# An attention step with paired PSUM banks, whole-batch loops, a shorter inverse square root, and GpSimd folding the keys' squares

## The edit

1. PSUM is four pairs of banks. Evacuations of keys, queries, probabilities, output and values, and the normalisation of the output, are one instruction over two banks where there were two instructions.
2. Each transpose of 128x128 becomes two of 64 rows, one into each bank of the pair.
3. `sq` and `tmp` have four chunks each where they had two. VectorE sums the squares at the end of the step, ahead of Newton, in two instructions.
4. GpSimd adds the upper half of each key head's squares onto the lower half, and VectorE sums only the lower halves of the keys.
5. GpSimd writes `x_lo`, behind its four additions.
6. The inverse square root takes nine instructions, not twelve; a constant is folded into the tables.
7. The loop over a sequence has four tiles in its body on all engines but TensorE, which keeps two.

```diff
-        pu, pt, ps, px = bank[0:2], bank[2:4], bank[4:6], bank[6:8]
+        pu, pt, ps, px = (ctx.enter_context(nc.psum_tensor(f"p{name}", [P, 2, CW], F32)) for name in ("u", "t", "s", "x"))
...
         # GpSimd
+            def split_x(slot, t, l, pos):
+                at = slice(slot * P, (slot + 1) * P)
+                pool.wait_ge(xt_ready, t + l + 1)
+                pool.tensor_tensor(x_lo[:, at], xs_all[:, bass.ds(pos, P)], x_hi[:, at].bitcast(F32), ALU.subtract)\
+                    .then_inc(x_split, 1)
...
                         pool.wait_ge(u_read, t * QC + c + 1)
-                        pool.tensor_tensor(r, r, tmp[:, c % 2, :], ALU.add).then_inc(rope_done, 1)
+                        pool.tensor_tensor(r, r, tmp[:, c, :], ALU.add).then_inc(rope_done, 1)
+                        if c == 1:
+                            s = halves(flat2(sq[:, 0:2, :]))
+                            pool.tensor_tensor(s[:, :, 0, :], s[:, :, 0, :], s[:, :, 1, :], ALU.add).then_inc(sq_folded, 1)
+                    split_x(1 - j % 2, t + 1, l, next_tile(j, b))
                     pool.wait_ge(newton, (t + 1) * NEWTON)
...
         # TensorE
+            def transpose_halves(pair, tile_of, done):
+                for i in range(8):
+                    for g in range(2):
+                        rows = slice(g * HALF, (g + 1) * HALF)
+                        mm = nc.tensor.transpose(pair[:, g, i * HALF:(i + 1) * HALF], tile_of(i, rows), idn[rows, rows])
+                mm.then_inc(done, 1)
...
-                for c in cs:
-                    pe.wait_ge(norm_done, t * QC + c + 1)
-                    ...
-                    for i in range(4):
-                        mm = nc.tensor.transpose(pt[c % 2][:, i * P:(i + 1) * P],
-                                                 rt[:, j % 2, c, i * P:(i + 1) * P], idn[:, :])
-                    mm.then_inc(tr_done, 1)
+                pe.wait_ge(norm_done, t * QC + cs[-1] + 1)
+                apart(pe)
+                transpose_halves(pt, lambda i, rows: rt[rows, j % 2, cs[0] + i // 4, i % 4 * P:(i % 4 + 1) * P], tr_done)
...
         # ScalarE
+            def values(j):
+                act.activation(v[:, j % 2, :, :], pu[:, :, :], ACT.Copy).then_inc(v_evac, 1)
...
             def turned(j, t, cs):
-                for c in cs:
-                    act.wait_ge(tr_done, t * QC + c + 1)
-                    ...
+                g = cs[0] // 2
+                act.wait_ge(tr_done, t * 2 + g + 1)
+                dst = qT[:, j % 2, :, :] if g else kT[:, :, j % 2 * P:(j % 2 + 1) * P]
+                act.activation(dst.rearrange("p i (a t) -> p i a t", t=HALF), halves_of(pt), ACT.Copy).then_inc(qk_evac, 1)
...
         # VectorE
+            def sum_squares(j, t, part, g):
+                if g == 0 and (part != "first" or j > 0):
+                    dve.wait_ge(newton, t * NEWTON)
+                s = halves(flat2(sq[:, 0:2, :]))[:, :, 0, :] if g == 0 else heads8(flat2(sq[:, 2:4, :]))
+                if g == 0:
+                    dve.wait_ge(sq_folded, t + 1)
+                dve.tensor_reduce(flat2(ss[:, 2 * g:2 * g + 2, :]), s, AX_X, ALU.add).then_inc(ss_ready, 1)
...
-                step(dve.tensor_scalar(h, s, -0.5, None, ALU.mult))
-                for _ in range(NEWTON_STEPS):
-                    step(dve.tensor_tensor(a, y, h, ALU.mult))
-                    step(dve.tensor_tensor(a, a, y, ALU.mult))
-                    step(dve.scalar_tensor_tensor(out=y, in0=a, scalar=1.5, in1=y, op0=ALU.add, op1=ALU.mult))
+                step(dve.tensor_tensor(a, s, y, ALU.mult))
+                step(dve.tensor_tensor(a, a, y, ALU.mult))
+                step(dve.scalar_tensor_tensor(out=b, in0=a, scalar=-10.0 / 3.0, in1=a, op0=ALU.add, op1=ALU.mult))
+                step(dve.scalar_tensor_tensor(out=y, in0=b, scalar=5.0, in1=y, op0=ALU.add, op1=ALU.mult))
+                step(dve.tensor_tensor(a, s, y, ALU.mult))
+                step(dve.tensor_tensor(a, a, y, ALU.mult))
+                step(dve.scalar_tensor_tensor(out=y, in0=a, scalar=-64.0 / 3.0, in1=y, op0=ALU.add, op1=ALU.mult))
...
         # VectorE, attention_step
-                if has[0]:
-                    stage(j, t, l, b, h)
                 if has[2]:
                     maxima(at[2], t - 2)
                 if has[0]:
-                    rotate(j, t, part, (0, 1), h)
+                    rotate(j, t, part, (0, 1))
                 if has[4]:
                     dve.wait_ge(wo_done, t - 3)
-                    add_stream(px[0], (b - 1) * SKEW + h * (2 * P) + j * P, P, resid_done)
-                ...
-                elif has[0]:
-                    sum_squares(j, t, part, range(QC))
-                    rotate(j, t, part, (2, 3), h)
+                    add_stream(px[:, 0, :], (b - 1) * SKEW + j * P, P, resid_done)
+                if has[0]:
+                    rotate(j, t, part, (2, 3))
                 if has[3]:
                     normalise(at[3], t - 3, part == "first")
                 if has[0]:
+                    sum_squares(j, t, part, 0)
+                    sum_squares(j, t, part, 1)
                     inverse_norms(j, t)
```

More of the change, by code:

```diff
@@ L85, in build @@
         diag_lo = sb("diag_lo", [P, N], F32R)
-        sq = sb("sq", [P, 2, CW])
+        sq = sb("sq", [P, QC, CW])
         rt = sb("rt", [P, 2, QC, CW])
-        tmp = sb("tmp", [P, 2, CW])
+        tmp = sb("tmp", [P, QC, CW])
         ss = sb("ss", [P, QC, 8])
@@ L129, in build @@
         sm = sb("sm", [P, 4, NT])
-        bank = [ctx.enter_context(nc.psum_tensor(f"bank{i}", [P, CW], F32)) for i in range(8)]
-        pu, pt, ps, px = bank[0:2], bank[2:4], bank[4:6], bank[6:8]
+        pu, pt, ps, px = (ctx.enter_context(nc.psum_tensor(f"p{name}", [P, 2, CW], F32)) for name in ("u", "t", "s", "x"))
+        bank = [two[:, i, :] for two in (pu, pt, ps, px) for i in range(2)]
         in_load = sem("in_load")
@@ L180, in build @@
         ss_ready = sem("ss_ready")
+        sq_folded = sem("sq_folded")
         u_read = sem("u_read")
@@ L233, in halves, with table, flat2, halves_of @@
             return ap.rearrange("p (h a d) -> p h a d", a=2, d=DH // 2)
-        def table(k, j, h):
-            return tab[:, k, bass.ds(h * 2 + j, 1), :].to_broadcast([P, 8, DH])
+        def table(k, j):
+            return tab[:, k, j, :].unsqueeze(1).to_broadcast([P, 8, DH])
+        def flat2(ap):
+            return ap.rearrange("p a n -> p (a n)")
+        def halves_of(two):
+            return two[:, :, :].rearrange("p a (i t) -> p i a t", t=HALF)
         def per_head(ap):
@@ L262, in live, with layer_steps @@
             return [j < d for d in range(5)]
-        def layer_steps(eng, l, more, attend, feed, meet, split=None, before_norm=None, before_feed=None, drained=False):
+        def layer_steps(eng, l, more, attend, feed, meet, split=None, before_norm=None, before_feed=None, drained=False,
+                        short=False):
             for j in range(1, NT):
@@ L273, in layer_steps @@
             with eng.Fori(1, B) as b:
-                with eng.Fori(0, NT // 2) as h:
-                    for j in range(2):
-                        attend("loop", j, l * TPL + b * NT + h * 2, l, b, h)
+                if short:
+                    with eng.Fori(0, NT // 2) as h:
+                        for j in range(2):
+                            attend("loop", j, l * TPL + b * NT + h * 2, l, b, h)
+                else:
+                    for j in range(NT):
+                        attend("loop", j, l * TPL + b * NT, l, b, 0)
             n = l * B
@@ L466, in meet @@
             def meet(l, n):
+                split_x(0, l * TPL + TPL, l + 1, 0)
                 tables(l + 1)
@@ L472, in _ @@
                 split(0, c)
+            split_x(0, 0, 0, 0)
             layers(pool, attention_step, ffn_step, meet, split)
@@ L591, in project @@
                     elif part != "first" or j > 1:
-                        pe.wait_ge(v_evac, t * 2 - 3 + c)
-                    three_terms(pu[c % 2], j, c, u_done)
+                        pe.wait_ge(v_evac, t - 1)
+                    three_terms(c % 2, j, c, u_done)
             def project_values(j, t, turned_next):
@@ L616, in turn_probabilities @@
                 if part != "first":
[L617 to L623, removed]
+                    pe.wait_ge(on_done, t)
+                apart(pe)
+                transpose_halves(px, lambda i, rows: pr[rows, j % 2, i, :, :].rearrange("p a s -> p (a s)"), pt_done)
             def apply(j, t, pair, after_output, heads):
                 if heads[0] == 0:
-                    pe.wait_ge(pt_evac, t * 2 + 2)
+                    pe.wait_ge(pt_evac, t + 1)
                     if after_output:
@@ L648, in turn_output @@
                 if after_turn:
[L649 to L655, removed]
+                    pe.wait_ge(qk_evac, (t + 2) * 2 + 2)
+                pe.wait_ge(on_done, t + 1)
+                apart(pe)
```

(94 more changed lines are left out.)

80 lines of the change are left out of this document (34 added, 46 removed).

## The program it belongs to

```python
HEADS, DIM_HEAD, WINDOW, DEPTH, QK_SCALE = 16, 64, 32, 6, 8.0

def l2norm(t):
    return t / jnp.maximum(jnp.linalg.norm(t, axis=-1, keepdims=True), 1e-12)

def attn_layer(x, Wqkv, qs, ksc, Wo):
    q, k, v = jnp.split(x @ Wqkv, 3, -1)          # each 16 heads of 64
    q, k = l2norm(q) * qs, l2norm(k) * ksc
    q = q * cos * scale + rotate_half(q) * sin * scale
    k = k * cos * inv + rotate_half(k) * sin * inv
    out = local_attention(q, k, v)                # blocks of 32 queries on 64 keys, softmax
    return merge_heads(out) @ Wo

for i in range(DEPTH):
    x = attn_layer(shift_tokens(x), ...) + x
    x = ffn_layer(shift_tokens(x), ...) + x
```

## The kernel as it stood

| what | before |
|---|---|
| median of 3 runs | 3786.34 us |
| profiled execution, its time | 3784.48 us |
| profiled execution, its span | 3782.5 us |
| TensorE matmul busy (share of span) | 3308.6 us (87%) |
| VectorE busy | 2982.3 us (79%) |
| ScalarE busy | 2631.0 us (70%) |
| GpSimd busy | 2097.7 us (55%) |
| longest idle of VectorE | 189.5 us, before the rotation's first multiply, on ScalarE's squares |
| mean granted TensorE clock | 0.981 of full |

### Its profile

The page is one execution under the profiler, slowest core; times in us unless marked ns, Lnnn a source line. Parts: engine busy times, 40 slices in busy tenths (PEclk is TensorE's granted clock), DMA queues, the critical chain, the costliest instruction groups (busy, mean ns, idle before and its releaser), DMA issues. The chain is left out here.

```text
span 3782.5 us, 168005 instructions
## 1 busy us (share of the span) xinstructions
PE 3308.6 (87%) x64464; PEld 2545.8 (67%) x64464; DVE 2982.3 (79%) x6906; ACT 2631.0 (70%) x9425; POOL 2097.7 (55%) x1958
## 2 busy tenths in 40 slices
PE   7599998889999979999888999997999998999986
PEld 4477777567777657777657777765777765777774
DVE  4688887688888578888668888758888857888866
ACT  4477777377777557777647777746777755888863
POOL 1455555665555555555465555555555556555643
PEclk9799999999999999999999999999999999999998
DMA  1011111011111111111102111201111111111110
GB/s 62 18 51 50 50 50 51 31 52 50 50 50 50 42 38 52 50 50 50 59 16 53 50 50 50 56 25 50 50 50 50 50 50 32 51 50 53 53 37 22
DMA packets 109797, 175.28 MB, mean 46 GB/s; under 512 B 26160, under 2 KB 32432, under 8 KB 108848
## 3 DMA queue, kind: packets, MB, share of 16 engines
q1 hardware_dynamic: 109616, 172.88, 16.8%
HBM read 19.69 MB, written 2.10 MB: 6 GB/s over the span
## 5 line engine op out<-in xcount | busy, mean ns | idle before, releaser
L421 POOL TENSOR_TENSOR rt<-rt,tmp 128x512 f32<-128x512 f32 x768 | 971.7, 1286 | 736.4 <-DVE tmp L1033 736.0
L426 POOL TENSOR_TENSOR rt<-rt,rn 128x512 f32<-128x512 f32 x768 | 786.4, 1053 | 526.4 <-DVE rn L1062 526.4
L839 ACT ACTIVATE pr<-bank,mx 128x64 f32<-128x64 f32 x3072 | 913.7, 335 | 9.9 <-DVE mx L1068 9.8
L581 PE MATMUL bank<-w_hi,x_lo 128*128 128x512 f32 x1152 | 536.4, 466 | 321.1 <-DVE tmp L1033 208.4
L830 ACT ACTIVATE sq<-bank 128x512 f32<-128x512 f32 x768 | 451.7, 600 | 375.6 <-PE bank L583 303.6
L839 ACT ACTIVATION_READ_ACCUMULATOR pr<-bank,mx 128x1 f32 x3072 | 704.2, 230 | 0.0
L1032 DVE TENSOR_TENSOR rt<-bank,tab 128x512 f32<-128x512 f32 x768 | 526.8, 686 | 200.3 <-ACT sq L830 189.5
L581 PEld LDWEIGHTS bank<-w_hi,x_lo 128*128 128x128 f32 x1152 | 219.5, 191 | 499.1 <-DVE tmp L1033 332.9
L1033 DVE TENSOR_TENSOR tmp<-bank,tab 128x512 f32<-128x512 f32 x768 | 522.4, 680 | 0.0
L1042 DVE TENSOR_REDUCE ss<-sq 128x8 f32<-128x512 f32 x768 | 490.8, 680 | 33.4 <-ACT sq L830 15.4
L583 PE MATMUL bank<-w_hi,x_hi 128*128 128x512 f32 x1152 | 461.3, 400 | 0.0
(11 more groups left out here) (129 smaller groups left out, 6365.2 us busy)
## 6 DMA issues: line engine op xcount, KB each, us to landing
vw<-v SPq DMA_DIRECT2D x768, 64.0 KB
vw<-v SPq DMA_DIRECT2D x384, 128.0 KB
vwx<-v SPq DMA_DIRECT2D x384, 128.0 KB
w_in<-wqkv SPq DMA_DIRECT2D x6, 1536.0 KB, 6.1
wo_s<-wo SPq DMA_DIRECT2D x6, 512.0 KB, 7.3
out<-x SPq DMA_DIRECT2D x8, 256.0 KB, 2.3
w_s<-w SPq DMA_DIRECT2D x6, 341.0 KB, 3.0
w_s<-w SPq DMA_DIRECT2D x6, 192.0 KB, 2.8
```

Source lines behind the costliest of these rows:

```text
L421: pool.tensor_tensor(r, r, tmp[:, c % 2, :], ALU.add).then_inc(rope_done, 1)
L426: pool.tensor_tensor(r, r, per_head(rn[:, j % 2, c, :]), ALU.mult).then_inc(norm_done, 1)
L581: nc.tensor.matmul(bank_[:, :], lo, w_h, start=True, stop=False)
L839: e = act.activation(pr[:, j % 2, c, par, :], ps[par][:, c * SLOTS:(c + 1) * SLOTS], ACT.Exp, bias=mx[:, j % 2, par, c:c + 1], accum_out=r ...
```

## Forecast, written ahead of the run

It took a ring of waits through all engines, closed by VectorE, to set the 15.69 us attention step; with TensorE's 14.1 us left as period, 1.6 us less in 192 steps saves about 305 us: 3480 us, range 3370 to 3620.

## Timing with the edit

New time over old: 0.8995, so faster.

| what | before | after |
|---|---|---|
| median | 3788.64 us (3783.44 to 3792.15, 4 runs) | 3407.26 us (3404.66 to 3410.37, 4 runs) |
| ratio | | 0.8995, 95% interval 0.8979 to 0.901 |
| profiled execution: time, span | 3784.48, 3782.5 us | 3404.66, 3402.5 us |
| TensorE matmul busy | 3308.6 us (87%) | 3096.6 us (91%) |
| VectorE busy | 2982.3 us (79%) | 2574.3 us (76%) |

The change takes 381 us, a tenth. Nearly all of it lies in the attention stage. In layer 2 (layers are counted from 0), from VectorE's first reciprocal to the last, the stage took 472.3 us (1394.9 to 1867.3) before and 409.1 us (1259.0 to 1668.2) after, 63 us less. The six layers together took 2825.6 us before and 2453.8 after, 372 us less; another 6.5 us are saved ahead of the first reciprocal (191.4 and 184.9). The stage that follows in layer 2 took 129.0 us before and 130.4 after.

The account below looks back on a forecast made before the run.

Parts of the forecast that it names:

- the ring of waits: Attention step: no engine is full, and a ring through all four engines sets the 15.69 us period.
- only the attention steps change, the feed-forward stays: The change acts on 192 attention steps, about 3010 of 3782 us; the feed-forward keeps its time.
- the ring closes over VectorE's `x_lo`: Attention step: `x_lo` waits behind Newton, the projection for it, the squares for the projection; VectorE then idles 0.96 us.
- about 1.5 us of new idle time: VectorE, rotation 2 and 3 before the sums: waits for squares behind ScalarE's eight exponentials and the keys' evacuation.
- VectorE loses 2.1 us of work, 11.6 us remain: VectorE per step: loses `x_lo` (0.7 to 1.2 us), 0.67 us of sums and 0.68 us of Newton.
- GpSimd reaches 11 us: GpSimd per step: gains the fold and `x_lo`, about 1.7 us; fold ends some 3 us before VectorE wants it.
- half-height transposes cost about what whole ones do: TensorE: halves cost about what eight whole transposes do, 1.04 us, since halves lie in different rows and can overlap.
- TensorE's 14.1 us: Attention step after the change: TensorE's partly modelled work and the ring without `x_lo` give a 14.1 us period.
- The feared other way: Half transposes do not overlap, 0.13 us each: 4.2 us more, period 18.3 us, about 4290 us; chance of slower 0.09.
- the forecast of 3480 us: Whole kernel: predicted time 3480 us, range 3370 to 3620; chance of faster 0.88.
- 1.6 us off 192 steps: Attention stage: every one of 192 steps shortens by 1.6 us, about 305 us in all.

## Review

### Why the prediction was right, and where it was mis-sized

The main cause of the 381 us is that VectorE left the ring of waits that set the attention step, by two moves: the sums of squares went behind the last rotation, and `x_lo` went to GpSimd. In the kernel before, TensorE waited for VectorE in two places of each step, here in its timeline:

```profile
1510.94 0.49 PE L581 MATMUL bank<-w_hi,x_lo 128*128 128x512 f32 x1 [0.50 <-DVE x_lo L1018]
...
1520.06 0.50 PE L581 MATMUL bank<-w_hi,x_lo 128*128 128x512 f32 x1 [0.84 <-DVE tmp L1033]
...
1521.25 0.50 PE L581 MATMUL bank<-w_hi,x_lo 128*128 128x512 f32 x1 [0.24 <-DVE tmp L1033]
```

The first is for `x_lo`, which stood on VectorE behind the Newton chain. The other two are for the banks that rotation 2 and 3 had yet to read, since that rotation stood behind 2.69 us of sums. None of the three waits is left in the timeline after. Given to the kernel before, the moved sums alone made it slower, 4066.7 us against 3785.8; the same with `x_lo` on GpSimd gave 3551.55, 234 us less and 61% of the gain. Taken out of the changed kernel, each costs: the sums back in their old place 267 us (3673.33 against 3406.73, both without the fold), `x_lo` back on VectorE 144 us (3551.62). The two sum to more than 381, so the parts don't add. `x_lo` moved alone in the kernel before was not run.

Of the other 147 us, 69 are the transposes in halves (3476.05 us with whole ones, 3407.26 with halves). The 75 us between 3551.55 and 3476.05 are the paired evacuations, the shorter Newton chain, the longer loop body and the fold together. The rest is the spread between runs.

Point by point:

- Predicted: only the attention steps change, the feed-forward stays. The stage between took 129.0 us before and 130.4 after in layer 2, so the time came out right, but by two effects that cancel. With the two moves alone in the kernel before, that stage took 123 us, and with whole transposes in the changed kernel 122 to 124; the halves, with their lower granted clock (0.92 against 0.96 and 0.97), gave the difference back.
- Predicted: the ring closes over VectorE's `x_lo`, and moving it opens the ring. Right as far as it goes. With `x_lo` put back, TensorE idled 0.88 us for it in each step and the step grew by 0.91 us, though VectorE had only 0.29 us more to do.
- Predicted: rotation 2 and 3 ahead of the sums brings about 1.5 us of new idle time. Measured 1.47 us. But the prediction booked the new order only as a cost, and this step was wrong in sign: once `x_lo` is on GpSimd the pause costs nothing, and the earlier rotation, which frees the banks for TensorE, was worth 267 us.
- Predicted: VectorE loses 2.1 us of work, 11.6 us remain. 11.3 us remain; the sums fell by 0.89 us (2.69 to 1.80) and not by 0.67. At least the fold's part of the saving paid nothing: without it, where VectorE's sums take 2.33 us and not 1.80, the kernel took 3406.73 us, the same as with it.
- Predicted: GpSimd reaches 11 us, with the fold some 3 us early. 10.6 us. The fold ended at 1512.81 and the sum began at 1514.40, 1.6 us later; early enough.
- Predicted: half-height transposes cost about what whole ones do, and TensorE's 14.1 us is what is left as the step. This is the mis-sized term, and it accounts for nearly all of the time under the forecast. From the start of one group to the start of the next, 16 halves take 0.55 us where 8 whole ones took 0.94, and the step is 13.24 us. With whole transposes put back TensorE had no pause in the loops, the step was 14.02 us and the kernel took 3476.05 us: there TensorE's work is the step, as the forecast of 3480 us supposed.
- The feared other way, a half that costs as much as a whole, did not come: a half-height weight load took 140 ns against 142 for a whole one, but the loads of the two halves overlap.

That 3476 us lies so near 3480 is in part luck. The prediction took 1.6 us off 192 steps. Only 168 steps, 28 in each layer, have the full length; a layer's last three took 7.8, 15.0 and 9.1 us before (layer 1). With whole transposes a full step lost 1.67 us, the six attention stages lost 271 us (2825.6 to 2554.4), and 32 us came from the five stages between them, which the prediction left unchanged.

The Trainium skill, in "TensorE: Matmul & The Clock Gate", Part 2, says that a weight load takes time by its columns and that the row count does not matter, and in Part 3 that a load overlaps a running multiply only when their row groups differ. The trace agrees with the first: 140 ns against 142 for half the rows and equal columns. It is in line with the second, 0.55 us against 0.94 for a group once the halves alternate between the two row groups; whether halves in one row group would overlap less, no run here shows.

Still open is how the 75 us divide among paired evacuations, the shorter Newton chain and the longer loop body, what `x_lo` on GpSimd alone would have done to the kernel before, and why the kernels with transposes in halves get the lower granted clock.

### What to carry to other kernels

When no engine is full, look for the smallest instruction that another engine waits for and that stands behind a long chain on its own engine: moving 0.29 us of work was worth 144 us here, and taking 0.5 us a step off the same engine nothing. Test such moves together as well as alone, since one of them can be a loss by itself (281 us here) and most of the gain beside the other. Before giving an engine's work to a neighbour, see whether the engine has a pause that the work fills for free.

### What the runs showed of the hardware

- An fp32 transpose of 128x128 as two of 64 rows into two PSUM banks: 16 halves 0.55 us, 8 whole ones 0.94 us, from the group's start to the next one's. Weight loads: 37 ns of covered time for each half and 112 for each whole one, though each lasts about 140.
- One ScalarE copy over two banks, 128x1024, took 1.02 us for output and probabilities; two copies of 128x512 in a row took 1.09 us from the first start to the last end. On VectorE the 128x1024 multiply took 1.22 us against 1.29 for two. The pair is a small saving.
- VectorE's sum of 128x512 with the lower half of each head (runs of 32 in 64) and that of 128x1024 together took 1.80 us, and two of 128x1024 2.33 us.
- Mean granted clock in the stage behind layer 0's attention: 0.89 to 0.92 in the four kernels with half transposes (0.92 as changed, 0.91 without the fold, 0.89 with the sums ahead as well, 0.92 with `x_lo` on VectorE), and 0.95 to 0.97 in the four with whole ones (0.96 before, 0.96 as changed otherwise, and 0.95 and 0.97 in the two edits of the kernel before). Steps of 13.2 to 14.7 us stand in the first group, of 14.0 to 17.3 us in the second. TensorE was busy for 0.90 of the attention ahead both in the kernel before (0.96) and with `x_lo` on VectorE (0.92), so that share does not tell them apart.
- The lower grant is not the only thing that sets the length of that stage: it took 129 us in the kernel before at 0.96, and 124 us with whole transposes at 0.96.
